# P's transposed layout: loaded from DRAM instead of turned on TensorE

## The chip, the cores and the metric

The kernel runs as one program on all 8 cores of a Trainium2 chip. Each core works on two of the 16 sequences, with all weights read by every core, and nothing is exchanged between cores. The time is device microseconds of the slowest core. The kernel before takes 183.98 us as the median of 3 runs (183.89 to 184.44).

Engines are named as the profile names them: PE is TensorE (PEld its weight loads), DVE is VectorE, ACT is ScalarE, POOL is GpSimd, SP is the engine that only issues DMAs here.

## The reference, cut to what matters

Token ids (16 x 128) pick rows of an embedding table E (32000 x 128), a matrix P (512 x 128) widens them to the model width, then one attention layer and one feed-forward layer with 4-bit weights follow.

```python
h = E[ids] @ P.T                                  # [.., 128] -> [.., 512]
h = h + attn(layernorm(h), w_in, w_out)           # q, k, v, a, g = split(x @ w_in.T, 5)
h = h + ffn(layernorm(h), gate, up, down)         # weights dequantized from 4 bits and block scales
```

## The kernel before, in words

A core has 256 tokens, as two tiles of 128. The program is written by hand for each engine: every engine runs its list in order and waits on semaphores, so the order in the source is the order on the chip.

The part that the change touches is the start, the embedding stage. P is used in two ways.

- In rows, `p_sb` [128, 4 x 128]: four blocks of 128 of P's 512 rows lie side by side, so that a partition holds a row's 128 embedding values. From these DVE sums the blocks (`p_sum`, L917), PE multiplies by 1/512 to get the mean row (`mean`, L603), and DVE subtracts it (`pc`, L919). With `pc` as weights PE multiplies each of the ten pieces of `w_in` (`fold`, L490): the product `wc` is a weight that acts on the 128 embedding values directly, with the layernorm's mean already taken out. Ten folds give ten pieces, and `make_piece` (L498) applies each to the scaled embeddings.
- In columns, `pt_sb` [128, 512]: partition = embedding value. With it `make_h` (L472) turns a tile's embeddings, already transposed in `emb_t`, into h of 128 tokens x 512, from which DVE takes mean and variance (`first_stats`, L768). `open_sum` (L478) makes the same product again later, as the start of the sum h + attention. `pt_sb` is made on the core: four transposes of 128 x 128 on PE against the identity `ident` (L600), into PSUM bank 5, and one copy on ACT (L394) from PSUM to SBUF.

The embeddings come in by two indirect DMAs of POOL (`emb<-table,rows`, L263, 128 rows of 512 bytes each), which wait for the row numbers that DVE makes (`rows_ready`, L911). DVE patches an id past the table's end (`take_last_row`, L763), PE turns each tile (`turn_emb`, L468), ACT copies it (`copy_emb`, L309), and then `make_h` follows. `keep_warm` (L464) is multiplications of zeros, 6 at the start and 2 ahead of the first fold, whose results are not used.

PE's order at the start is: two small products, 6 warming products, the last table row's spread (L595), the four transposes of P, the mean (L603), 2 warming products, `fold(0)`, `turn_emb(0)`, `turn_emb(1)`, `make_h(0)`, `make_h(1)`, `fold(1)`, `turn_embs(0..1)`, `fold(2)`, two `make_piece`, `fold(3)` and so on.

SP's queue in order: ids, `p_rows` (256 KB), piece 0 of `w_in` (512 KB), then behind `rows_ready` piece 1, then behind `pool_zero` (which POOL sets after it has issued both gathers) the scales (768 KB), piece 2, the first packed weights (384 KB), piece 3, the second packed weights, pieces 4 to 9, `w_out` (1 MB).

Of the kernel before, what the change touches and what calls it, by code (L numbers as in the profile page):

```python
# [13 lines left out]
ACT = mybir.ActivationFunctionType  # L14
AX_X = mybir.AxisListType.X

P = 128
# [7 lines left out]
KT = D // P  # L25
# [29 lines left out]


FOLD_BANK, PIECE_BANK, PIECE_BANKS = 2, 4, 3
IOTA_BANK, SPARE_BANK, LAST_BANK, PT_BANK, MEAN_BANK, EMB_BANK = 6, 0, 1, 5, 3, 4
SPARE_FIRST = 100
RATE_BANK = SUM_BANK = WARM_BANK = 7  # L60
X2_BANK, GATE_BANK = 2, 4
# [29 lines left out]
        self.wait(self.mark(instruction))  # L91


def lm_layer(nc, ids, table, p_rows, w_in, w_out, all_scales, packed, scale_parts, out):
    with ExitStack() as ctx:
        def sb(name, shape, dt):
            return ctx.enter_context(nc.sbuf_tensor(name, shape, dt))
# [1 line left out]
        def sem(name):  # L99
            return ctx.enter_context(nc.semaphore(name))  # L100
# [21 lines left out]
        p_sb = early[:, at_p:at_p + D].rearrange("p (k e) -> p k e", k=KT)  # L122
        pc = early[:, at_p + D:at_p + 2 * D].rearrange("p (k e) -> p k e", k=KT)
        pt_sb = early[:, at_p + 2 * D:at_p + 3 * D]
# [10 lines left out]
        def unit_buffer(i):  # L135
# [10 lines left out]
        ident = sb("ident", [P, P], F32)  # L146
# [24 lines left out]
        ps = ctx.enter_context(nc.psum_tensor("ps", [P, 8, W], F32))  # L171

        ids_in, p_in, scales_in, w_out_in = sem("ids_in"), sem("p_in"), sem("scales_in"), sem("w_out_in")
# [6 lines left out]
        zeros_ready, ones_ready, iota_turned, ident_ready, mask_ready, rows_ready = (  # L180
            sem("zeros_ready"), sem("ones_ready"), sem("iota_turned"), sem("ident_ready"), sem("mask_ready"),
            sem("rows_ready"))
        p_summed, p_turned, pt_copied, mean_made, pc_ready = (
            sem("p_summed"), sem("p_turned"), sem("pt_copied"), sem("mean_made"), sem("pc_ready"))
        starts_zero, norm_ready, pool_zero, pmax_ready, gmax_ready, s_up_ready, scales_scaled, parts_ready, undo_ready = (
            sem("starts_zero"), sem("norm_ready"), sem("pool_zero"), sem("pmax_ready"), sem("gmax_ready"), sem("s_up_ready"), sem("scales_scaled"),
            sem("parts_ready"), sem("undo_ready"))
# [33 lines left out]
        @block.sync  # L221
        def _(sp):
            def load_w_in(j):
                sp.dma_start(flat(w_in_sb[:, j]), w_in[j]).then_inc(w_in_in[j], 16)

            def load_packed(g):
                if g >= PACKED_SLOTS:
                    sp.wait_ge(codes_ready, g - PACKED_SLOTS + 1)
                sp.dma_start(packed_sb[:, g % PACKED_SLOTS, :], packed[g]).then_inc(packed_in[g % PACKED_SLOTS], 16)

            sp.dma_start(ids_sb[:, :], ids).then_inc(ids_in, 16)
            sp.dma_start(flat(p_sb), p_rows).then_inc(p_in, 16)
            load_w_in(0)

            sp.wait_ge(rows_ready, 1)
            load_w_in(1)
            sp.wait_ge(pool_zero, 1)
            sp.dma_start(flat(scales_sb), all_scales).then_inc(scales_in, 16)
            load_w_in(2)
            load_packed(0)  # L240
            load_w_in(3)
            load_packed(1)
            for j in range(4, N_PIECES):
                load_w_in(j)
            sp.dma_start(flat(w_out_sb), w_out).then_inc(w_out_in, 16)
            for g in range(2, GROUPS):
                load_packed(g)
            for i, (t, first, count) in enumerate(OUT_TILES):
                sp.wait_ge(out_ready, i + 1)
                sp.dma_start(out[t][:, first:first + count], h[:, t, first:first + count]).then_inc(out_stored, 16)  # L250
            sp.wait_ge(out_stored, 16 * len(OUT_TILES))
# [35 lines left out]
        def _(act):  # L287
# [102 lines left out]
            nc.scalar.dma_start(last_row[:, :], table[VOCAB - 1:VOCAB, :]).then_inc(last_in, 16)  # L390
            act.wait_ge(zeros_ready, 1)
            nc.scalar.activation(warm[:, 0:1], bias[:, 0:1], ACT.Sqrt)
            act.wait_ge(p_turned, 1)
            nc.scalar.activation(pt_sb, ps[:, PT_BANK, :], ACT.Copy).then_inc(pt_copied, 1)  # L394
            copy_wc(0)
            copy_emb(0)
            copy_emb(1)
# [63 lines left out]
        def _(pe):  # L461
# [4 lines left out]
            def turn_emb(t):  # L466
                pe.wait_ge(emb_ready, t + 1)
                nc.tensor.transpose(ps[:, EMB_BANK + t, 0:P], emb[:, t, :], ident[:, :]).then_inc(emb_turned, 1)  # L468

            def make_h(t):  # L470
                pe.wait_ge(emb_copied, t + 1)
                nc.tensor.matmul(ps[:, t, :], emb_t[:, tile_tokens(t)], pt_sb, start=True, stop=True)\  # L472
                    .then_inc(h_made, 1)
# [10 lines left out]
            def fold(i):  # L484

                pe.wait_ge(w_in_in[i], 16)
                if i >= 2:
                    pe.wait_ge(wc_copied, i - 1)
                for kt in range(KT):
                    last = nc.tensor.matmul(ps[:, FOLD_BANK + i % 2, 0:UCP], pc[:, kt, :], w_in_sb[:, i, kt, :],  # L490
                                            start=(kt == 0), stop=(kt == KT - 1))
                last.then_inc(wc_made, 1)
# [71 lines left out]
            def down(s):  # L564
# [17 lines left out]
                if s < STEPS - 1:  # L582
# [11 lines left out]
            pe.wait_ge(last_in, 16)  # L594
            nc.tensor.matmul(ps[:, LAST_BANK, 0:P], ones[0:1, :], last_row[:, :],  # L595
                             start=True, stop=True).then_inc(last_spread, 1)
            pe.wait_ge(ident_ready, 1)
            pe.wait_ge(p_in, 16)
            for kt in range(KT):
                last = nc.tensor.transpose(ps[:, PT_BANK, kt * P:(kt + 1) * P], p_sb[:, kt, :], ident[:, :])  # L600
            last.then_inc(p_turned, 1)
            pe.wait_ge(p_summed, 1)
            nc.tensor.matmul(ps[:, MEAN_BANK, 0:P], mean[:, :], p_sum[:, :], start=True, stop=True)\  # L603
                .then_inc(mean_made, 1)
            keep_warm(WARM_P)
            pe.wait_ge(pc_ready, 1)
            fold(0)
            turn_emb(0)
            pe.wait_ge(pt_copied, 1)
            turn_emb(1)  # L610
            make_h(0)
            make_h(1)
            fold(1)
# [445 lines left out]
```

## Time and profile before

| | |
|---|---|
| median of 3 runs | 183.98 us (183.89 to 184.44) |
| the profiled execution's own time | 184.83 us |
| span of its slowest core (core 4) | 183.0 us, so 1.83 us lie outside |
| spans of the 8 cores | 181.0 to 183.0 us |
| PE busy | 174.5 us (95% of the span) |
| DVE, ACT, POOL busy | 134.9, 89.6, 10.0 us |
| HBM read | 16.91 MB |
| the chain that ended last | PE 88%, DVE 6%, DMA 3% |

The page gives busy time by engine, the chain of work that ended last (followed back from the last instruction), and groups of instructions with their mean duration and what ended the idle time before them. An instruction's line is its line in the kernel. A float32 matrix product of PE shows as two instructions in the trace, so the 4 products of a fold stand as "x8"; a transpose shows as one, so the four of L600 stand as "x4". A row of the windows has, behind each engine's busy us, how many instructions it had in that window, then the granted clock (PEclk, 1.00 is full), the busy share of the DMA engines and what they moved in GB/s. "To landing" is the time from a transfer's issue to the moment its semaphore is set.

### The profile page before, as it was taken

The page shows a single profiled execution, that of the slowest core. Times are in us where ns is not written, and L with a number is a line of the kernel's source. Part 1 is how long each engine was busy: PE and PEld are TensorE (multiplying, and loading weights), DVE is VectorE, ACT ScalarE, POOL GpSimd, SP SyncE. Part 2 cuts the span into 40 slices and gives each one's busy share as a digit, 9 for nine tenths or more (in the row PEclk, how much of TensorE's full clock was granted, in tenths as well). Part 3 has the DMA queues.
Part 4 walks back from the last instruction along what each step waited for, and adds up shares of the span by engine and source line. Part 5 has one row for each costly group of instructions (what it writes and reads, how often), then busy time and mean ns, then how long its engine had stood idle before and what let it go on. Part 6 is the DMA issues. An engine that isn't in the chain of part 4 may idle for free.

```text
span 183.0 us, 3239 instructions; the slowest of 8 cores (181.0 to 183.0 us)
## 1 busy us (share of the span) xinstructions
PE 174.5 (95%) x1356; PEld 139.3 (76%) x1356; DVE 134.9 (74%) x207; ACT 89.6 (49%) x110; POOL 10.0 (5%) x19
## 2 busy tenths in 40 slices
PE   6959999999888999999999999999999999999994
PEld 3526898885368997878878787787878878787762
DVE  5317989798797999999999779597787953603113
ACT  3112559738386964747717715653561574111200
POOL 3400110010000100101001001000100000000000
PEclk9987999999999999999999999999999999999999
DMA  4889999859000343602705500700510000000003
GB/s 47 272 232 314 334 354 337 345 144 205 0 5 0 77 98 90 164 8 90 172 0 137 126 0 0 175 0 0 140 36 0 0 4 0 0 4 0 0 4 115
DMA packets 4976, 18.43 MB, mean 101 GB/s; under 512 B 705, under 2 KB 962, under 8 KB 4834
## 3 DMA queue, kind: packets, MB, share of 16 engines
q1 hardware_dynamic: 3600, 11.01, 18.9%
q0 software_dynamic: 1360, 7.21, 16.0%
q8 instruction: 11, 0.18, 0.4%
q14 instruction: 3, 0.02, 0.0%
q10 hardware_dynamic: 2, 0.00, 0.0%
HBM read 16.91 MB, written 1.31 MB: 100 GB/s over the span
## 4 chain that ended last, share of the span: by engine, by line
PE 88%; DVE 6%; DMA 3%; issue 1%; POOL 1%; ACT 0%; DVEq 0%
PE ps L551 45%; PE ps L576 23%; PE ps L490 9%; PE ps L498 4%; DMA early<-table,rows 3%; PE ps L530 2%; PE ps L472 2%; DVE w L717 1%; DVE w L722 1%; PE ps L478 1%; PE ps L514 1%; DVE stats L860 1%; POOL early L263 1%; PE ps L505 0%; PE ps L523 0%
## 5 line engine op out<-in xcount | busy, mean ns | idle before, releaser
L551 PE MATMUL ps<-x2T,w 128*128 128x256 f16 (+1 forms) x480 | 43.5, 251 | 0.6 <-DVE w L722 0.6
L551 PE MATMUL ps<-x2T,early 128*128 128x256 f16 x384 | 43.2, 273 | 0.0
L551 PEld LDWEIGHTS ps<-x2T,w 128*128 128x128 f16 x480 | 39.0, 98 | 4.6 <-DVE w L722 0.8
L551 PEld LDWEIGHTS ps<-x2T,early 128*128 128x128 f16 x384 | 37.6, 98 | 4.4
L882 DVE SCALAR_TENSOR_TENSOR region<-region,undo,ps 128x512 f32<-128x512 f32 x16 | 12.0, 747 | 24.3 <-PE ps L551 24.3
L388 ACT ACTIVATE region<-region 128x512 f16<-128x512 f32 x16 | 10.1, 631 | 33.8 <-DVE region L882 33.8
L299 ACT ACTIVATE early<-codes 128x2048 f16<-128x2048 fp8e4 x12 | 22.7, 1895 | 0.0
L299 ACT ACTIVATE w<-codes 128x2048 f16<-128x2048 fp8e4 x12 | 22.7, 1902 | 0.0
L576 PE MATMUL ps<-w,region 128*128 128x256 f16 (+1 forms) x144 | 22.1, 308 | 0.0
L576 PE MATMUL ps<-early,region 128*128 128x256 f16 (+1 forms) x144 | 21.8, 308 | 0.0
L381 ACT ACTIVATE region<-ps,undo 128x512 f32<-128x512 f32 x16 | 10.9, 682 | 22.1 <-PE ps L551 22.1
L490 PE MATMUL ps<-early 128*128 128x256 f32 x80 | 19.2, 388 | 0.3 <-DVE early L919 0.3
L576 PEld LDWEIGHTS ps<-w,region 128*128 128x128 f16 x144 | 14.1, 98 | 6.7
L576 PEld LDWEIGHTS ps<-early,region 128*128 128x128 f16 x144 | 14.1, 98 | 6.8
L490 PEld LDWEIGHTS ps<-early 128*128 128x128 f32 x80 | 15.4, 196 | 3.8 <-issue 1.0
L717 DVE TENSOR_TENSOR w<-w,scl 128x2048 f16<-128x2048 f16 x12 | 14.6, 1220 | 0.1
L722 DVE TENSOR_TENSOR early<-early,scl 128x2048 f16<-128x2048 f16 x12 | 14.7, 1222 | 0.0
L717 DVE TENSOR_TENSOR early<-early,scl 128x2048 f16<-128x2048 f16 x12 | 14.7, 1222 | 0.0
L722 DVE TENSOR_TENSOR w<-w,scl 128x2048 f16<-128x2048 f16 x12 | 14.6, 1218 | 0.0
L888 DVE TENSOR_TENSOR region<-region 128x512 f16<-128x512 f32 x16 | 11.0, 688 | 1.4 <-ACT region L388 1.4
L257 POOL DMA_DIRECT2D scl<-scale_parts x8 | 4.1, 518 | 97.4 <-DVE w L722 65.1
L498 PE MATMUL ps<-embs_t,wc 128*128 128x256 f32 x36 | 8.8, 381 | 0.0
(124 smaller groups left out, 143.4 us busy)
## 6 DMA issues: line engine op xcount, KB each, us to landing
scl<-scale_parts POOLq DMA_DIRECT2D x8, 768.0 KB, 6.0
early<-w_in SPq DMA_DIRECT2D x10, 512.0 KB, 12.2
packed_sb<-packed SPq DMA_DIRECT2D x8, 384.0 KB, 9.2
w_out_sb<-w_out SPq DMA_DIRECT2D x1, 1024.0 KB, 19.7
w<-all_scales SPq DMA_DIRECT2D x1, 768.0 KB, 7.7
scale_parts<-w POOLq DMA_DIRECT2D x1, 768.0 KB, 9.3
early<-p_rows SPq DMA_DIRECT2D x1, 256.0 KB, 4.3
out<-h SPq DMA_DIRECT2D x1, 256.0 KB, 2.1
```

Of the source, the lines that this page charges most:

```text
L257: nc.gpsimd.dma_start(scl[:, g % 2].rearrange("p s m w -> p (s m w)"), src)\
L299: nc.scalar.activation(slots[g % SLOTS][:, 1, m], src, ACT.Copy, scale=CODE_UNIT)\
L381: nc.scalar.activation(th[:, s % 2, :], ps[:, GATE_BANK + 2 * (s % 2), :], ACT.Gelu_apprx_tanh, scale=undo[:, 0:1]).then_inc(gelu_done, 1)
L388: nc.scalar.activation(inter[:, s % INTER_SLOTS, 0, :], th[:, s % 2, :], ACT.Copy).then_inc(inter_hi, 1)
L490: last = nc.tensor.matmul(ps[:, FOLD_BANK + i % 2, 0:UCP], pc[:, kt, :], w_in_sb[:, i, kt, :], start=(kt == 0), stop=(kt == KT - 1))
L498: last = nc.tensor.matmul(dst, wc[:, i % WC_SLOTS, c * P:(c + 1) * P], embs_t[:, :].rearrange("p (t s) -> p t s", t=TT), start=True, stop= ...
L551: last = nc.tensor.matmul(ps[:, GATE_BANK + 2 * b + m, i * TOK + first:i * TOK + first + count], w[:, ws, m, kt // 2, at:at + P], x2T[:, x ...
L576: last = nc.tensor.matmul(ps[:, bank, 0:count], inter[:, b, xs, at:at + P], w[:, ws, 2, i, col:col + count], start=(s == 0 and i == 0 and ...
L717: V_.tensor_tensor(by_half(slots[g % SLOTS][:, 0, m]), by_half(slots[g % SLOTS][:, 1, m]), scl[:, g % 2, 0, m, :].unsqueeze(1).broadcast_t ...
L722: V_.tensor_tensor(low, low, scl[:, g % 2, 1, m, :].unsqueeze(1).broadcast_to([P, 4, GW]), ALU.mult)\
L882: V_.scalar_tensor_tensor(th[:, b, :], th[:, b, :], undo[:, 1:2], ps[:, GATE_BANK + 2 * b + 1, :], ALU.mult, ALU.mult).then_inc(inter_read ...
L888: V_.tensor_tensor(inter[:, i, 1, :], th[:, s % 2, :], inter[:, i, 0, :], ALU.subtract)\
```

## The change

The columns of P are prepared as a further DRAM input, `p_cols` [128, 512], and SP loads it straight into `pt_sb`, behind piece 1 of `w_in` and ahead of the wait for `pool_zero` and of the scales. PE's four transposes with their two waits, ACT's copy, and the PSUM bank are gone. The wait for the identity moves to `turn_emb(0)`; the wait for ACT's copy becomes a wait for the DMA, ahead of `make_h(0)`.

```diff
-def lm_layer(nc, ids, table, p_rows, w_in, w_out, all_scales, packed, scale_parts, out):
+def lm_layer(nc, ids, table, p_rows, p_cols, w_in, w_out, all_scales, packed, scale_parts, out):
...
             sp.wait_ge(rows_ready, 1)
             load_w_in(1)
+            sp.dma_start(pt_sb, p_cols).then_inc(pt_in, 16)
             sp.wait_ge(pool_zero, 1)
             sp.dma_start(flat(scales_sb), all_scales).then_inc(scales_in, 16)
...
             nc.scalar.activation(warm[:, 0:1], bias[:, 0:1], ACT.Sqrt)
-            act.wait_ge(p_turned, 1)
-            nc.scalar.activation(pt_sb, ps[:, PT_BANK, :], ACT.Copy).then_inc(pt_copied, 1)
             copy_wc(0)
...
-            pe.wait_ge(ident_ready, 1)
-            pe.wait_ge(p_in, 16)
-            for kt in range(KT):
-                last = nc.tensor.transpose(ps[:, PT_BANK, kt * P:(kt + 1) * P], p_sb[:, kt, :], ident[:, :])
-            last.then_inc(p_turned, 1)
             pe.wait_ge(p_summed, 1)
...
             fold(0)
+            pe.wait_ge(ident_ready, 1)
             turn_emb(0)
-            pe.wait_ge(pt_copied, 1)
             turn_emb(1)
+            pe.wait_ge(pt_in, 16)
             make_h(0)
...
+        "p_cols": array(L0_tok_P).T,
```

PE's list from the warming products to `make_h`, before the change (`ps` is PSUM; `early` is the buffer in which `p_sb`, `pc`, `pt_sb`, `w_in_sb` and the embeddings all lie):

```order
L464 MATMUL ps<-zeros 128x512 x6
L595 MATMUL ps<-last_row,ones 128x128
L600 MATMUL ps<-ident,early 128x128 x4
L603 MATMUL ps<-p_sum,mean 128x128
L464 MATMUL ps<-zeros 128x512 x2
L490 MATMUL ps<-early 128x256 x4
L468 MATMUL ps<-ident,early 128x128 x2
L472 MATMUL ps<-early,emb_t 128x512 x2
```

The same place after it:

```order
L463 MATMUL ps<-zeros 128x512 x6
L594 MATMUL ps<-last_row,ones 128x128
L597 MATMUL ps<-p_sum,mean 128x128
L463 MATMUL ps<-zeros 128x512 x2
L489 MATMUL ps<-early 128x256 x4
L467 MATMUL ps<-ident,early 128x128 x2
L471 MATMUL ps<-early,emb_t 128x512 x2
```

The row of the four transposes is gone; nothing else of PE's list moves.

SP's queue of transfers at the same time, as a difference (`w<-all_scales` are the scales):

```order
 L232 DMA early<-p_rows 128x512
 L224 DMA early<-w_in 128x1024 x2
-L238 DMA w<-all_scales 128x1536
+L237 DMA early<-p_cols 128x512
+L239 DMA w<-all_scales 128x1536
 L224 DMA early<-w_in 128x1024
 L229 DMA packed_sb<-packed 128x3072
```

One transfer of 256 KB stands between the first two pieces of `w_in` and the scales; all that comes behind keeps its order.

## Rows read from the trace of the kernel before

**Rows 1.** Cores: span of each, mean granted clock of PE.

```profile
core 1: 182.1 us, clock 1.000
core 2: 181.0 us, clock 1.000
...
core 4: 183.0 us, clock 0.991
...
core 6: 182.3 us, clock 1.000
```

**Rows 2.** Chain that ended last, core 4: start us, us, what.

```profile
5.70 5.91 DMA early<-table,rows
...
12.38 3.00 PE ps L472 x4
```

**Rows 3.** Timeline of PE, core 4: start us, us, engine, line, operation, [idle before <-releaser].

```profile
6.00 0.66 PE L600 MATMUL ps<-ident,early 128*128 128x128 f32 x4
6.61 0.49 PE L603 MATMUL ps<-p_sum,mean 128*128 128x128 f32 x2
...
7.88 1.99 PE L490 MATMUL ps<-early 128*128 128x256 f32 x8 [0.35 <-DVE early L919]
...
12.08 0.30 PE L468 MATMUL ps<-ident,early 128*128 128x128 f32 x1 [1.93 <-DVE early L763]
...
17.57 1.89 PE L490 MATMUL ps<-early 128*128 128x256 f32 x8
```

**Rows 4.** Timeline of PE, core 2.

```profile
7.58 1.99 PE L490 MATMUL ps<-early 128*128 128x256 f32 x8 [0.35 <-DVE early L919]
...
11.11 0.30 PE L468 MATMUL ps<-ident,early 128*128 128x128 f32 x1 [1.43 <-DVE early L763]
...
15.34 1.99 PE L490 MATMUL ps<-early 128*128 128x256 f32 x8
```

**Rows 5.** Timeline of PE, core 6.

```profile
6.10 1.11 PE L600 MATMUL ps<-ident,early 128*128 128x128 f32 x4
7.01 0.63 PE L603 MATMUL ps<-p_sum,mean 128*128 128x128 f32 x2
...
8.42 3.78 PE L490 MATMUL ps<-early 128*128 128x256 f32 x8
...
16.85 1.90 PE L490 MATMUL ps<-early 128*128 128x256 f32 x8
```

**Rows 6.** Timeline of PE, core 1: the fold of piece 3.

```profile
20.04 1.89 PE L490 MATMUL ps<-early 128*128 128x256 f32 x8
```

**Rows 7.** Timeline of DVE, core 6: the sum over P's blocks.

```profile
5.46 1.03 DVE L917 TENSOR_REDUCE p_sum<-early 128x128 f32<-128x512 f32 x1 [1.27 <-DMA early<-p_rows]
```

**Rows 8.** Windows, core 4: busy by engine (x), PEclk, DMA share, GB/s.

```profile
12.00:13.00 1.00, 0.92 (x3) 0.62 (x4) 0.00 (x0) 0.28 (x1) 0.00 (x0) 0.84 0.95 303
13.00:14.00 1.00, 1.00 (x2) 0.37 (x2) 0.30 (x1) 0.00 (x0) 0.00 (x0) 0.50 0.94 307
```

**Rows 9.** Timeline of ACT, core 4.

```profile
6.70 0.60 ACT L394 ACTIVATE early<-ps 128x512 f32<-128x512 f32 x1 [3.93 <-PE ps L600]
```

**Rows 10.** Timeline of SP's queue, core 4.

```profile
1.64 2.60 SPq L224 DMA_DIRECT2D early<-w_in  x2
6.82 0.33 SPq L238 DMA_DIRECT2D w<-all_scales  x1
```

**Rows 11.** DMA issues of core 4: KB each, median us to landing.

```profile
early<-p_rows SPq DMA_DIRECT2D x1, 256.0 KB, 4.3
...
early<-table,rows POOLq DMA_INDIRECT x2, 5.6
```

**Rows 12.** DMA issues of core 2, window 7.1:7.3: piece 2 of `w_in`.

```profile
early<-w_in SPq DMA_DIRECT2D x1, 512.0 KB, 8.1
```

**Rows 13.** Timeline of SP's queue, core 1: the issue of piece 3.

```profile
8.09 0.60 SPq L224 DMA_DIRECT2D early<-w_in  x1
```

**Rows 14.** DMA issues of core 1, window 8.0:8.2: piece 3 of `w_in`.

```profile
early<-w_in SPq DMA_DIRECT2D x1, 512.0 KB, 11.5
```

More of the change, by code:

```diff
@@ L57 @@
 FOLD_BANK, PIECE_BANK, PIECE_BANKS = 2, 4, 3
-IOTA_BANK, SPARE_BANK, LAST_BANK, PT_BANK, MEAN_BANK, EMB_BANK = 6, 0, 1, 5, 3, 4
+IOTA_BANK, SPARE_BANK, LAST_BANK, MEAN_BANK, EMB_BANK = 6, 0, 1, 3, 4
 SPARE_FIRST = 100
@@ L182, in lm_layer @@
             sem("rows_ready"))
-        p_summed, p_turned, pt_copied, mean_made, pc_ready = (
-            sem("p_summed"), sem("p_turned"), sem("pt_copied"), sem("mean_made"), sem("pc_ready"))
+        p_summed, pt_in, mean_made, pc_ready = (
+            sem("p_summed"), sem("pt_in"), sem("mean_made"), sem("pc_ready"))
         starts_zero, norm_ready, pool_zero, pmax_ready, gmax_ready, s_up_ready, scales_scaled, parts_ready, undo_ready = (
```

## The prediction

> **What bounds the kernel now.** I read the spans of all cores first, because the metric is the slowest of eight. The eight programs are the same, yet the spans run from 181.0 us (core 2) over 182.1 and 182.3 (cores 1 and 6) to 183.0 (core 4) [rows 1]. Then I asked each core's PE timeline when `fold(2)` starts: 15.34 on core 2 [rows 4], 16.85 on core 6 [rows 5], 17.57 on core 4 [rows 3]. What is left from there to the end of the span is 165.66, 165.45 and 165.43 us. So everything behind `fold(2)` costs the same on each core within 0.25 us, PE is the bound there, and a shift of `fold(2)` goes one to one into the span. The question is only what the change does to the first 17 us.
>
> Those are not the same on all cores. There are two kinds.
>
> In the first kind (cores 2 and 4) the four transposes take 0.66 us and `fold(0)` 1.99 us [rows 3, 4]. PE is then through with `fold(0)` by 9.9 us and sits idle ahead of the second `turn_emb`, 1.43 us on core 2 and 1.93 us on core 4, until the second embedding gather has landed [rows 3, 4]; the chain of waits of core 4 says the same, with 5.91 us of the gather on it [rows 2].
>
> In the second kind (core 6 stands for six cores) the same transposes take 1.11 us and `fold(0)` 3.78 us [rows 5]. At 3.78 against 1.99 this is TensorE at the lower of its two levels, 1.2 GHz against 2.4, for nearly the whole fold. Here PE has no idle time in front of its folds, and its list is the path.
>
> Core 4 shows a third thing. After its 1.93 us of idle the granted clock goes to 0.84 and 0.50 (1.2 GHz) [rows 8], and `make_h` takes 3.00 us on the chain [rows 2]. From the second `turn_emb` to `fold(2)` it needs 17.57 - 12.08 = 5.49 us, core 2 with 1.43 us of idle and no fall needs 15.34 - 11.11 = 4.23. The fall costs 1.26 us, and it makes core 4 the slowest core.
>
> The profiled execution's own time is 184.83 us, 1.83 above its span. The median of the runs shown, 183.98, minus the same 1.83 is a span of 182.15, which is where cores 1 and 6 lie and not core 4. So I take the median as a run in which no core's clock fell back, and the profiled execution as one in which one did.
>
> **The change, part by part.**
>
> *Four transposes gone from PE.* Core 6: the transposes start at 6.10, the mean product at 7.01, so they hold 0.91 us of its list [rows 5]. They can't give all of it back: the mean product also waits for DVE's sum of P, which ends at 5.46 + 1.03 = 6.49 [rows 7]. So the mean product starts at about 6.5 and not 7.01, 0.5 us earlier, and the fold behind it as well. Where the clock rises in the middle of the fold, a rise at the same moment leaves later work ahead by what the transposes cost at full clock, 6.61 - 6.00 = 0.61 at most [rows 3]. Both come to 0.5; bounds 0 (all of it lost in a wait further on) and 0.9. Core 4: the mean product starts at 6.61 and the transposes before it end at 6.66, they overlap a wait for the same sum, and behind `fold(0)` the core waits 1.93 us for the gather anyway [rows 3]. Gain 0, whatever goes. Core 2 is the same with 1.43 us [rows 4].
>
> *The transposes as activity.* They might help to bring the clock up. On core 6 they ran, and the fold at 8.42 still ran slow [rows 5], so I cost their loss at 0; if it counted, a fold would lose up to 3.78 - 1.99 = 1.79 us. The Trainium skill (TensorE: Matmul & The Clock Gate, Part 4: PE-mode transpose) says that transposes don't count as PE work for the full clock; by that rule too the loss is 0, and core 6 agrees in so far as its fold was still slow behind them.
>
> *ACT's copy gone.* 0.60 us, with 3.93 us of idle time ahead of it [rows 9], and read only by `make_h` much later. 0. The moved wait for the identity: the identity feeds the transposes at 6.00 already [rows 3], and `turn_emb(0)` comes after `fold(0)`. 0.
>
> *One more issue on SP.* It falls between 1.64 + 2.60 = 4.24 us and the scales' issue at 6.82, where SP waits for POOL [rows 10]. 0 for SP.
>
> *The new wait, `make_h` on P's columns.* An equal transfer, `p_rows`, took 4.3 us to landing and the small gathers in the same stretch 5.6 to 5.9 [rows 2, 11]. Issued at 4.3 this lands between 8.6 and 10.2; `make_h` starts at 12.38 on core 4 [rows 2], and on core 2 not before 11.11 + 0.1 [rows 4]. Hidden by at least 0.9 us. Behind this wait would queue all of PE.
>
> *256 KB more ahead of the scales and of pieces 2 to 9.* At 303 GB/s [rows 8] that is 262,144 B / 303 = 0.87 us for everything behind it. Lower bound 0, if the DMA engines have that much idle time in between. I take 0.5, nearer the upper end, since the stream behind is dense. What is late next? Piece 2: on core 2 it is issued at 6.82 + 0.33 = 7.15 [rows 10] and lands 8.1 us later, 15.25 [rows 12], and `fold(2)` starts at 15.34 [rows 4]. No slack at all: core 2 gets 0.5 us slower, to 181.5, which the slowest of eight hides. Piece 3 on core 1: 8.09 + 11.5 = 19.6 [rows 13, 14], its fold starts at 20.04 [rows 6]. Slack 0.45. With PE 0.5 earlier the fold would want to start at 19.54 and the piece comes at 20.1. Core 1 gains nothing and stays at 182.1 to 182.2. Core 6, if its transfers are as those of core 1 or a little better, gains 0.3 to 0.5: 181.8 to 182.0.
>
> *Sum.* For the profiled execution: core 4 keeps its 183.0, so it would again take about 184.8. For a run without the fallen clock: PE -0.5 and the stream +0.5 in part, core 6 at about 181.9, core 1 at about 182.1, the slowest of eight 182.0 instead of 182.15. With 1.83 outside it comes to 183.8 us. The own range of this case is 183.45 to 184.4.
>
> **The rivals.**
>
> *The clock falls in more runs (slower).* The place is the gap of PE ahead of the second `turn_emb`. 1.43 us of idle left the clock up, 1.93 brought it down [rows 3, 4]; between these it decides. The transposes are work that stands in front of that gap and goes, up to 0.61 us [rows 3], so core 2's kind goes from 1.43 to as much as 2.0 us; and the gather that ends the gap shares the DMA engines with 256 KB more. The price is that of core 4: 183.0 in place of 182.15, so +0.85, 184.8 us. Against it: where the sum of P is late, as on core 4, the gap doesn't grow; and only two of eight cores are of this kind. For it: one core in one run is enough, and of the four times shown the profiled one (184.83) and perhaps the slowest (184.44) have it already. The Trainium skill (TensorE: Matmul & The Clock Gate, Part 1: The HAM clock gate) says that an idle TensorE is put back to half clock, which is this rival; the trace agrees with the fall on core 4. The skill (DMA: Bandwidth & Descriptors, Queues, rings and completion order) also has each DMA engine take turns between the queues with work; by that the gather doesn't wait behind the whole of the new transfer, but shares with it.
>
> *The stream has room (faster).* If the DMA engines move the 256 KB in gaps, pieces 2 and 3 keep their landings, core 1 gains its 0.45 and core 6 its 0.5, and the slowest is 181.6 to 181.7: 183.4 us.
>
> *The stream is full.* All 0.87 us arrive at piece 3: on core 1 it lands at 20.5, 0.4 behind its fold's start of before, 182.5 and a time of 184.4 us.
>
> *P's columns come late.* They would have to take over 6.9 us; each us beyond that is a us more. Nothing in the rows points to it; 185 us.
>
> **How the numbers follow.** Forecast 0.46 at 183.8; more falls of the clock 0.28 at 184.8; room in the stream 0.16 at 183.4; full stream 0.08 at 184.4; late columns 0.02. A measurement of this kernel can tell about 0.3% from no change, 183.43 to 184.53. Faster by more: 0.16 and a small part of the forecast's own range, 0.20. Slower by more: 0.28 and 0.02, 0.30. Within: 0.50. The range is 183.3 to 184.9.
>
> **What would show it.** Right: no L600 and no L394 in the new profile; on cores of the second kind the mean product at 6.1 to 6.5 instead of 7.01, `fold(0)` up to 0.5 to 0.9 us earlier; the wait of `make_h` never put down to the new transfer; the first wait for a piece of `w_in` visible at `fold(2)` or `fold(3)` on some core; scales and pieces landing 0.3 to 0.9 us later. The span minus the start of `fold(2)` still 165.4 to 165.7. Wrong: `fold(2)` on the slowest core 0.5 us or more ahead of 16.85 with no wait on DMA (the faster rival), or a granted clock of 0.50 in a window behind 12 us on one core in most runs (the slower one), or `fold(0)` slow on all eight cores (the transposes did count).

## The result, and the profile after

The change makes the kernel slower. Over 17 runs each it takes 185.81 us (184.43 to 187.59) and the kernel before 184.15 us (183.79 to 185.12). The ratio of the two is 1.0062, 95% interval 1.0039 to 1.0085; of 184.15 us that is 1.14 us. It leaves out slow executions, of the change's 17 the one of 187.59 us (over 1.5% above its fastest), which is also the one that was traced. The medians themselves lie 1.66 us apart, and why they differ from the ratio the record doesn't show; the loss is 1.1 to 1.7 us, by the way it is taken. Forecast was 183.8 us, range 183.3 to 184.9, with 0.30 on slower.

Line numbers of the new kernel on PE: L594 is the last row's spread, L597 the mean product, L463 the zeros, L489 a fold, L467 the turns of the embeddings, L471 `make_h`, L481 the turns of the scaled ones.

Spans and mean granted clock of the cores with the change, as in [rows 1]:

```profile
core 0: 181.8 us, clock 1.000
core 1: 182.0 us, clock 1.000
core 2: 185.8 us, clock 0.991
core 3: 183.8 us, clock 0.991
...
core 6: 182.7 us, clock 0.991
```

Before, one core stood at 0.991; now three do, and they are the three slowest. At least one such core is there in nearly every execution: over the 17 runs of the change, 26 of 136 cores have a mean clock of 0.993 or less, in 15 of the 17 runs. For the kernel before only the one trace shows it on this chip, one core of eight.

PE of core 2, the slowest (start us, us, engine, line, operation, idle before and releaser):

```profile
6.62 0.49 PE L597 MATMUL ps<-p_sum,mean 128*128 128x128 f32 x2 [0.67 <-DVE p_sum L912]
...
7.89 1.99 PE L489 MATMUL ps<-early 128*128 128x256 f32 x8 [0.35 <-DVE early L914]
12.27 0.32 PE L467 MATMUL ps<-ident,early 128*128 128x128 f32 x1 [2.38 <-DVE early L758]
12.82 0.47 PE L467 MATMUL ps<-ident,early 128*128 128x128 f32 x1 [0.23 <-DVE early L758]
13.09 3.30 PE L471 MATMUL ps<-early,emb_t 128*128 128x512 f32 x4
...
18.41 0.82 PE L489 MATMUL ps<-early 128*128 128x256 f32 x3
```

Its list ran `fold(0)` at full clock and then stood still for 2.38 us until DVE had the first embeddings. `make_h` behind it takes 3.30 us, on cores without a fall 1.9 to 2.2. `fold(2)` starts at 18.41, 0.84 us behind the 17.57 of the worst core before [rows 3]. The granted clock of the same core (busy by engine, then clock, DMA share, GB/s), as in [rows 8]:

```profile
12.00:13.00 1.00, 0.50 (x2) 0.32 (x2) 0.43 (x2) 0.28 (x1) 0.00 (x0) 0.71 0.92 262
13.00:14.00 1.00, 1.00 (x2) 0.50 (x2) 0.00 (x0) 0.28 (x1) 0.00 (x0) 0.50 0.85 300
...
16.00:17.00 1.00, 1.00 (x5) 0.70 (x4) 0.63 (x2) 0.29 (x1) 0.00 (x0) 1.00 1.01 289
```

0.50 is 1.2 GHz: the clock went down behind the idle time and came back between 15 and 17 us.

What did PE wait for? The DMA issues of core 2 (KB each, us to landing), as in [rows 11]:

```profile
early<-p_rows SPq DMA_DIRECT2D x1, 256.0 KB, 4.4
early<-p_cols SPq DMA_DIRECT2D x1, 256.0 KB, 8.0
...
early<-table,rows POOLq DMA_INDIRECT x2, 7.2
```

The two gathers took 7.2 us, where they took 5.6 before on the core that was slowest then. The new transfer took 8.0 us, not the 4.3 of an equal one that was first in the queue.

A core of the other kind, whose `fold(0)` runs at the lower clock (core 0):

```profile
6.11 0.80 PE L597 MATMUL ps<-p_sum,mean 128*128 128x128 f32 x2
...
7.68 3.78 PE L489 MATMUL ps<-early 128*128 128x256 f32 x8
11.25 0.63 PE L467 MATMUL ps<-ident,early 128*128 128x128 f32 x2
...
16.17 1.90 PE L489 MATMUL ps<-early 128*128 128x256 f32 x8
```

Here the transposes' time is saved: the mean product starts at 6.11 and not 7.01, `fold(0)` at 7.68 and not 8.42 [rows 5]. `fold(2)` at 16.17 lies well inside the 15.92 to 16.85 that such cores had before.

Core 2's span holds something else. `fold(2)` to the end is 185.8 - 18.41 = 167.4 us, where [rows 1, 3 to 5] gave 165.4 to 165.7, and core 3 has 183.8 - 18.14 = 165.7. The last instruction of DVE on core 2:

```profile
181.24 0.48 DVE L989 SCALAR_TENSOR_TENSOR h<-ps,undo,h 128x256 f32<-128x256 f32 x1 [0.17 <-PE ps L575]
```

It ends at 181.72, and the span ends 4.08 us later; on the seven other cores that distance is 2.14 to 2.38. So 1.8 us of this core come from the landing of the output, and this is a second place where the change costs time. From the end of that instruction to the end of the span, core 2 shows in its DMA queues (packets, MB, share of the engines; then the last transfer of the output):

```profile
q1 hardware_dynamic: 404, 0.47, 33.4%
q8 instruction: 1, 0.02, 2.2%
out<-h SPq DMA_DIRECT2D x1, 128.0 KB, 3.7
```

The same stretch of core 3:

```profile
q1 hardware_dynamic: 402, 0.46, 55.8%
out<-h SPq DMA_DIRECT2D x1, 128.0 KB, 1.9
```

The single packet of the queue that the profile calls "instruction" falls between the output's packets on core 2; on core 3 it came 3.3 us ahead of the end of that DVE instruction. What all traces together say of it stands at the end of the experiments.

### The profile page after: what moved, and what is told of

Read it like the earlier page. It is cut to its first block, busy times and chain, and to the rows that moved or that the text cites. A ratio compares the mean times of both kernels' runs of the same rounds, so it can differ in the third digit from the quotient of the medians.

```text
span 185.8 us, 3231 instructions; the slowest of 8 cores (181.8 to 185.8 us)
## 1 busy us (share of the span) xinstructions
PE 174.0 (94%) x1352; PEld 138.5 (75%) x1352; DVE 134.8 (73%) x207; ACT 89.1 (48%) x109; POOL 10.0 (5%) x19
## 3 DMA queue, kind: packets, MB, share of 16 engines
HBM read 17.17 MB, written 1.31 MB: 99 GB/s over the span
## 4 chain that ended last, share of the span: by engine, by line
PE 86%; DVE 6%; DMA 4%; issue 1%; POOL 1%; ACT 0%; DVEq 0%
PE ps L550 44%; PE ps L575 22%; PE ps L489 8%; PE ps L497 4%; DMA early<-table,rows 4%; PE ps L529 2%; PE ps L471 2%; DVE w L712 1%; DVE w L717 1%; PE ps L477 1%; PE ps L513 1%; DVE stats L855 1%; POOL early L264 1%; PE ps L504 0%; PE ps L522 0%
## 5 line engine op out<-in xcount | busy, mean ns | idle before, releaser
L489 PE MATMUL ps<-early 128*128 128x256 f32 x80 | 18.8, 382 | 0.3 <-DVE early L914 0.3
L489 PEld LDWEIGHTS ps<-early 128*128 128x128 f32 x80 | 14.9, 191 | 3.4 <-DVE early L914 0.8
L322 ACT ACTIVATE wc<-ps 128x256 f32<-128x256 f32 x10 | 3.8, 382 | 12.1 <-PE ps L489 12.1
```

## The experiments

Theory A: the 256 KB ahead of the gathers hold them back; PE, which has lost the transposes as well, idles longer ahead of the turns; the clock falls on more cores, and the slowest of eight pays for it. Rivals: the missing transposes do it alone; the transfer does it alone; late pieces of `w_in` do it; the late output does it.

The experiments ran in four groups on other chips. There the clock of every traced core also goes to 0.81 in one to four stretches, the first of which begins between 16.8 and 43 us. The kernel before is slower there as well (its median is 189.0, 189.0, 191.5 and 190.7 us in the four groups). That adds 1 to 9 us to what lies behind `fold(2)`, differently from core to core, and the times of the kernels hardly differ; where a time is missing below, there is no interval for it. What was edited lies in front of that. So each kernel is read by its cores' first 17 us, eight cores to a trace, and the end, where the output lands, for itself behind the experiments. The table has means over cores. "Gather" is the first gather's time to landing, "idle" PE's idle time from `fold(0)` to `make_h`, "falls" the cores whose four instructions of `make_h` took over 2.5 us (others 1.9 to 2.2), the last columns the start of `fold(2)`, mean core and slowest core of each trace.

| kernel | cores | gather | idle | falls | mean | slowest |
|---|---|---|---|---|---|---|
| before | 8 | 5.03 | 0.72 | 1 | 16.43 | 17.57 |
| the change | 24 | 6.79 | 1.00 | 5 | 16.69 | 18.41, 18.23, 18.37 |
| without its transfer | 24 | 5.27 | 0.58 | 0 | 16.03 | 16.71, 17.17, 16.84 |
| transfer alone | 24 | 6.60 | 0.78 | 1 | 16.24 | 17.40, 17.49, 16.78 |
| half of it alone | 8 | 5.86 | 0.44 | 0 | 16.16 | 16.77 |
| twice of it alone | 8 | 7.65 | 0.67 | 1 | 17.18 | 19.04 |
| columns behind the gathers | 16 | 5.24 | 0.59 | 0 | 16.31 | 16.79, 17.17 |
| same, scales later | 8 | 5.39 | 0.61 | 1 | 16.41 | 17.66 |
| four products in the gap | 16 | 6.72 | 0.79 | 0 | 16.50 | 17.33, 17.45 |
| piece 1 behind the gathers | 8 | 4.04 | 0.70 | 1 | 16.81 | 17.73 |

**The change again (e7_change_again, e15_change).** No edit.

> The change as it is, for a time beside the other kernels of this group. Theory A (the 256 KB ahead of the gathers delay them; with the transposes gone as well PE idles 1.9 us or more on some core and its clock falls): the first gather takes 6 us or more to landing, one to three cores fall, 184.8 to 186.0 us where the kernel before has 184.2. Theory B (the loss is in the later stages, pieces 2 and 3 of w_in or the output store): no core falls ahead of 16 us, and the loss shows as a wait behind fold(2).

> The change as it is. Both needed: fold(2) on the slowest core at 17.5 to 18.5 us, a fallen clock ahead of 16 us on one to three cores, slower than before by 0.3 to 0.8%. If late pieces of w_in were the loss: a wait for a piece in front of fold(2) or fold(3), and no fallen clock.

e7: ratio 1.0029 (1.0001 to 1.0057), slower also there. One fall, on core 6, after 2.55 us of idle; first gather 6.1 to 7.5 us; `fold(2)` on the slowest core at 18.23. e15: one fall, 18.37. Neither trace has a wait for a piece of `w_in` behind `fold(1)` that makes a core slowest: `fold(2)` comes 2.2 us behind `fold(1)` on 15 of the 16 cores, as before, and what lies behind `fold(2)` is 165.4 to 165.7 us on seven of the eight cores of the first trace. The rival of late pieces falls. The late output doesn't: e7's slowest core, core 0 with 187.5 us, has no fall and starts `fold(2)` at 16.78, but its output lands 4.23 us behind DVE's end (core 1's 3.79). The fallen core 6 comes second with 186.5 us. My Theory B for e7 had named the output store, though with no fall and a wait behind `fold(2)`. The times of e15 give no interval, so its 0.3 to 0.8% are not shown.

The fall in e15 is of another sort. PE of its core 3, and its clock:

```profile
5.38 0.54 PE L594 MATMUL ps<-last_row,ones 1*128 1x128 f32 x2
6.89 0.49 PE L597 MATMUL ps<-p_sum,mean 128*128 128x128 f32 x2 [0.97 <-DVE p_sum L912]
7.21 0.59 PE L463 MATMUL ps<-zeros 128*128 128x512 f16 x2
8.16 3.05 PE L489 MATMUL ps<-early 128*128 128x256 f32 x8 [0.35 <-DVE early L914]
12.13 0.66 PE L467 MATMUL ps<-ident,early 128*128 128x128 f32 x2 [0.93 <-DVE early L758]
13.04 3.31 PE L471 MATMUL ps<-early,emb_t 128*128 128x512 f32 x4 [0.24 <-ACT emb_t L310]
```

```profile
8.00:9.00 1.00, 0.84 (x4) 0.77 (x5) 0.10 (x1) 0.00 (x0) 0.00 (x0) 0.97 0.93 356
9.00:10.00 1.00, 1.00 (x4) 0.82 (x3) 0.00 (x0) 0.00 (x0) 0.00 (x0) 0.50 1.21 293
...
15.00:16.00 1.00, 1.00 (x3) 0.43 (x2) 0.84 (x2) 0.00 (x0) 0.00 (x0) 0.62 1.02 287
```

The clock was up early (0.54 us for L594, 0.79 on a slow core) and fell at 9 us, inside `fold(0)`. Ahead of it PE had idled 0.97 us between the last row's spread and the mean product, and 0.35 ahead of the fold. That hole is where the transposes used to stand. Then it stayed at 0.50 to beyond 15 us, with 1.17 us of further idle. So on this core the fall came before any gather, behind the hole that the transposes leave. It is one core; none of the 24 without the transfer, which have the same hole, did it.

**The change without its transfer (e1, e8, e16).** `make_h` and `open_sum` read P's rows in place of its columns.

```diff
-            sp.dma_start(pt_sb, p_cols).then_inc(pt_in, 16)
...
-            pe.wait_ge(pt_in, 16)
+            pe.wait_ge(p_in, 16)
...
-                nc.tensor.matmul(ps[:, t, :], emb_t[:, tile_tokens(t)], pt_sb, start=True, stop=True)\
+                nc.tensor.matmul(ps[:, t, :], emb_t[:, tile_tokens(t)], flat(p_sb), start=True, stop=True)\
```

> The change without its transfer: no transposes, no copy, and no load of P's columns; make_h and open_sum read P's rows in the place of its columns, so h and all behind it hold other numbers. Theory A (the 256 KB delay the gathers, and PE's longer idle lets its clock fall): the gathers land as before the change (the second by 10.3 to 11.6 us), at most one core shows a granted clock of 0.993 or less, and the time is 183.5 to 184.2 us, not slower than before. Theory B (the transposes' absence itself opens the gap of PE and costs the clock): gathers as before, but two or three cores at 0.993 or less, and 184.8 to 185.8 us as with the change.

> The change without its transfer, again (make_h and open_sum read P's rows in the place of its columns, so the numbers differ). Theory A: gathers take about 5.2 us as before, idle time ahead of the second turn stays under 1.9 us on nearly all cores, fold(2) starts 0.3 us earlier than before on average, and the time is 0.1 to 0.6 us under the kernel before. Theory B: as the change.

> The change without its transfer (make_h and open_sum read P's rows in the place of its columns). Theory A: idle under 1.8 us on nearly every core, fold(2) on the mean core at 16.0, on the slowest at 16.7 to 17.2; not slower than before. If the missing transposes were the loss by themselves: two or three falls and 0.3% or more slower.

Gathers at 5.27 us, no fall on 24 cores, `fold(2)` at 16.03 on the mean core, the earliest of all kernels, and at 17.17 or earlier on the slowest. Time: e8 1.0002 (0.9968 to 1.0036). By the starts of `fold(2)` theory A holds and the saving is real, 0.4 us against before (whose 16.43 is from one trace, 16.27 without its fallen core) and 0.2 against the transfer alone. It does not show in the time, where I had expected 0.1 to 0.6 us for e8; part of the reason is the late output, which five of these 24 cores have, e8's slowest (188.2 us) among them. e16 has no interval, so "not slower than before" is not shown there. A core with a fast `fold(0)` (e1, core 5; here L488 is the fold, L466 the turn):

```profile
7.68 1.99 PE L488 MATMUL ps<-early 128*128 128x256 f32 x8 [0.35 <-DVE early L913]
10.24 0.30 PE L466 MATMUL ps<-ident,early 128*128 128x128 f32 x1 [0.57 <-DVE early L757]
11.39 0.33 PE L466 MATMUL ps<-ident,early 128*128 128x128 f32 x1 [0.85 <-DVE early L757]
```

1.42 us of idle where core 2 of the change had 2.61. The four such cores had 0.60 to 1.44.

**The transfer alone (e2, e9, e17).** The kernel before, with the load into a spare buffer at the place of the change.

```diff
             load_w_in(1)
+            sp.dma_start(spare_pt[:, :], p_cols).then_inc(pt_in, 16)
             sp.wait_ge(pool_zero, 1)
```

> The kernel before with the new transfer alone, into a buffer that nobody reads; transposes and copy stay. Theory A: the gathers land 0.5 to 1.5 us later than before, scales and pieces too, and the time is 184.8 to 185.6 us: most of the change's loss without the change's saving. Theory B: the landings move by under 0.3 us and the time stays at 183.9 to 184.4 us.

> The transfer alone, again, with transposes and copy in place. Theory A in its first form (the transfer makes the loss by itself): 0.6 us or more above before. Theory A in its second form, which the starts of fold(2) of the first round speak for (the late gather costs little where the transposes keep PE's idle under 1.9 us, and it needs both): 0 to 0.5 us above before, and no or one core with a fallen clock. Theory B: at least 0.8 us above before.

> The transfer alone, transposes and copy in place. Theory A (both needed): first gather 6.5 to 6.8 us, at most one fall, fold(2) on the mean core at 16.1 to 16.4, within 0.3% of before. If the transfer makes the loss by itself: as the change, mean core at 16.7 to 17.0.

The first gather takes 6.60 us as with the change: the transfer causes all of its lateness. But only one of 24 cores falls, and the mean core starts `fold(2)` at 16.24. Time: e9 1.002 (0.9996 to 1.0045). e17 has one of its cores at 7.5 us for the gather and no fall. My first expectation for e2 (most of the loss by itself) failed; the second form, written for e9, held. The one fall, core 4 of e9, has 1.82 us of idle. Of the change's cores with a fast `fold(0)` four of five fell (idle 1.92 to 2.85; the fifth had 1.60), of this kernel's one of eight (0.92 to 1.82). With the transposes such a fold starts 0.3 us later (7.83 against 7.50 us, means), and the rest of the difference is that the second gathers of those few cores landed earlier here, which I can't tell from chance.

**Half and double (e11, e12).** Half of each row, and the transfer twice.

```diff
-            sp.dma_start(spare_pt[:, :], p_cols).then_inc(pt_in, 16)
+            sp.dma_start(spare_pt[:, 0:D // 2], p_cols[:, 0:D // 2]).then_inc(pt_in, 16)
```

```diff
-            sp.dma_start(spare_pt[:, :], p_cols).then_inc(pt_in, 16)
+            sp.dma_start(spare_pt[:, 0:D], p_cols).then_inc(pt_in, 16)
+            sp.dma_start(spare_pt[:, D:2 * D], p_cols).then_inc(pt_in, 16)
```

> The kernel before with half of the new transfer (128 rows of 1 KB, 128 KB) at the same place, into a buffer that nobody reads. Theory A by bytes (the gathers wait for what the queue holds in bytes): the first gather takes halfway between 5.1 us (none) and 6.7 us (256 KB), 5.7 to 6.2 us. Theory A by pieces (each of the transfer's 128 rows costs the same turn, however long it is): 6.5 to 6.9 us. Theory B (the transfer isn't what delays them): 5.1 us.

> The kernel before with the new transfer twice (2 x 256 KB) at the same place. Theory A: the first gather takes 7.8 to 8.8 us (5.1, plus twice the 1.6 of one transfer, if it hasn't started by then), and PE's idle ahead of the turns exceeds 1.9 us on each core whose fold(0) is fast, so its clock falls there. If the gathers share with the transfer rather than wait behind it, the second copy adds less than half of the first, 6.7 to 7.4 us. Theory B: 5.1 us.

The gathers, none to double (core 0 of half, core 0 of double; median of the two gathers):

```profile
spare_pt<-p_cols SPq DMA_DIRECT2D x1, 128.0 KB, 5.7
early<-table,rows POOLq DMA_INDIRECT x2, 5.2
```

```profile
spare_pt<-p_cols SPq DMA_DIRECT2D x2, 256.0 KB, 6.9
early<-table,rows POOLq DMA_INDIRECT x2, 7.4
```

First gather by KB ahead: 5.03 to 5.27 (0), 5.86 (128), 6.60 (256), 7.65 (512). Up to 256 KB it is 0.7 us for each 128 KB, so bytes decide and not the number of rows; the second 256 KB adds 1.05 us, less than the 1.3 to 1.6 of the first. The Trainium skill (DMA: Bandwidth & Descriptors, Queues, rings and completion order) says that a DMA engine takes turns between queues with work, so the small gather should share rather than wait; the measured delay, 1.3 to 1.6 us, is longer than the 0.87 us that the whole 256 KB take at 303 GB/s [rows 8], which is more waiting than I had read from that rule, and the measurement decides. My expectation of 7.8 to 8.8 for double was too high by a little, and "a fall on each core whose fold(0) is fast" could not be seen, as no core had one; the one fall, 1.75 us of idle, is on a core whose clock rose within the fold.

**The columns behind the gathers (e3, e14), and the scales behind piece 2 as well (e13).**

```diff
             load_w_in(1)
-            sp.dma_start(pt_sb, p_cols).then_inc(pt_in, 16)
             sp.wait_ge(pool_zero, 1)
+            sp.dma_start(pt_sb, p_cols).then_inc(pt_in, 16)
```

```diff
-            sp.dma_start(flat(scales_sb), all_scales).then_inc(scales_in, 16)
             load_w_in(2)
+            sp.dma_start(flat(scales_sb), all_scales).then_inc(scales_in, 16)
```

> The change with the load of P's columns issued behind the wait for POOL's two gathers, still ahead of the scales. Theory A: the gathers land as before the change (second one by 10.3 to 11.6 us); P's columns are issued at 6.8 and land at 11 to 12.5 us, so make_h may now wait for them by up to 0.5 us; time 183.7 to 184.5 us, at least 0.8 us under the change. Theory B: no change against the change, 184.9 to 185.8 us.

> The change with P's columns behind the wait for the gathers, again. Theory A: first gather 5.1 to 5.5 us to landing, time within 0.4 us of the kernel before and at least 0.8 us under the change. Theory B: as the change.

> The change with P's columns behind the wait for the gathers, and the scales (768 KB) moved behind piece 2 of w_in. With the columns there, fold(2) came 2.2 to 2.7 us behind fold(1) instead of 2.2, a wait for piece 2. Theory A: gathers land as before the change (5.1 us), fold(2) comes 2.2 us behind fold(1) on all cores, fold(2) on the slowest core at 16.2 to 16.8 us, and the time is 0.2 to 0.8 us under the kernel before; it is 0.3 us over it if DVE's maximum of the scales (at 15.6 to 17 us) now waits for them and holds up what follows. Theory B: no change against the change.

Placed there, the transfer leaves the gathers alone (5.24 us), and none of 16 cores falls. But `fold(2)` of the mean core, 16.31, is no earlier than an unfallen core's before: now piece 2 is waited for. e3, core 2:

```profile
15.72 0.62 PE L481 MATMUL ps<-ident,early 128*128 128x128 f32 x2
16.70 1.56 PE L489 MATMUL ps<-early 128*128 128x256 f32 x6 [0.36 <-DMA early<-w_in]
```

Time: e3 1.004 (0.9983 to 1.0096), so the 0.8 us under the change that I expected are not shown. With the scales later (e13) the wait for piece 2 is gone (2.19 us from `fold(1)` to `fold(2)` on unfallen cores), but on core 7 the columns themselves came last:

```profile
9.82 0.47 PE L467 MATMUL ps<-ident,early 128*128 128x128 f32 x2
12.11 3.53 PE L471 MATMUL ps<-early,emb_t 128*128 128x512 f32 x4 [1.82 <-DMA early<-p_cols]
```

Both gathers were in by 10 us, and PE waited 1.82 us for the columns; its clock fell. In e14 the columns were already waited for on three of eight cores, by 0.66 to 0.95 us; core 4:

```profile
11.81 1.98 PE L471 MATMUL ps<-early,emb_t 128*128 128x512 f32 x4 [0.95 <-DMA early<-p_cols]
```

e14 and e13 have no interval for their times, and e13's `fold(2)` on the slowest core, 17.66, missed the 16.2 to 16.8 that I expected. So this place trades the gather's wait for the columns' own. No gain is shown.

**Piece 1 behind the gathers (e10).** The columns stay ahead, 512 KB go behind.

```diff
-            load_w_in(1)
             sp.dma_start(pt_sb, p_cols).then_inc(pt_in, 16)
             sp.wait_ge(pool_zero, 1)
+            load_w_in(1)
```

> The change, with piece 1 of w_in (512 KB) moved behind the wait for POOL's gathers and P's columns (256 KB) left ahead of it: the gathers now share with 256 KB less than before the change and 512 KB less than with it. Theory A: the gathers take 4 to 4.8 us to landing, no core falls, and the time is 183.0 to 183.9 us, under before, unless fold(1) waits for piece 1 (issued at 6.8, needed at 12.6 to 14), which it may by up to 0.5 us. Theory B: as the change or worse, since pieces come later still.

Gathers at 4.04 us, the fifth point that they follow how much SP has issued ahead of and beside them. One core falls, where I had expected none: core 4, behind 1.89 us of idle. But all later pieces land later, e.g. on core 0:

```profile
17.32 1.99 PE L489 MATMUL ps<-early 128*128 128x256 f32 x8 [1.72 <-DMA early<-w_in]
```

The wait that I had expected at `fold(1)` came at `fold(2)`, up to 1.8 us, and the time is that of before, 1.0001 (0.9973 to 1.0028), where I had expected it to be faster.

**Four products of zeros in the gap (e4, e18).**

```diff
             turn_emb(0)
+            keep_warm(WARM_GAP)
             turn_emb(1)
```

> The change with four more products of zeros on PE between the two turns of the embeddings, where it idles (0.22 us each at full clock, 0.43 at half). Theory A with the clock as its larger part: no core or one with a granted clock of 0.993 or less, the slowest cores lose their fall (1.0 to 1.3 us each), and the time is 184.3 to 184.9 us, though a core whose clock is still low in fold(0) pays up to 0.9 us more. If the lateness of the gather alone is the loss, and the clock none of it: 185.3 us or more.

> The change with four more products of zeros between the two turns of the embeddings. Theory A: no fall, make_h at full clock on all cores (1.9 us), fold(2) on the slowest core at 17.3 or less, and a time under the change by 0.5 us or more on the same chip. If the gather's lateness alone was the loss: no gain.

No fall on 16 cores, six of them with a fast `fold(0)`. e18, core 5, has the latest gather of all, and PE idles 2.22 us in two parts with the products in between:

```profile
7.88 1.99 PE L489 MATMUL ps<-early 128*128 128x256 f32 x8 [0.35 <-DVE early L915]
11.45 0.30 PE L467 MATMUL ps<-ident,early 128*128 128x128 f32 x1 [1.58 <-DVE early L759]
11.59 1.03 PE L463 MATMUL ps<-zeros 128*128 128x512 f16 x4
13.26 0.33 PE L467 MATMUL ps<-ident,early 128*128 128x128 f32 x1 [0.64 <-DVE early L759]
13.42 1.89 PE L471 MATMUL ps<-early,emb_t 128*128 128x512 f32 x4
```

`make_h` at 1.89 us: the clock stayed up, and `fold(2)` came at 17.34, 4.08 us behind the second turn, where the fallen cores 2 and 3 of the change need 5.59 and 5.51. It is 0.8 to 1.1 us ahead of four of the change's five fallen cores (18.14 to 18.41; the fifth, core 6 of the first trace, had early gathers and came at 17.09), though its second turn is at least 0.4 us later than theirs on cores 2 and 3. A mean core without a fall starts `fold(2)` at 16.33 with the change, so of the 1.8 to 2.1 us that the four are late the fall is the larger part. The slowest core of e18, 17.45, is 0.15 us above what I had expected. The gain of 0.5 us in the time that I had expected is not shown: these groups have no interval for it.

**The late output, over all traces.** On 132 of the 144 cores the end of the last DVE instruction lies 2.1 to 2.4 us ahead of the span's end, on the other 12 it is 3.5 to 4.5. The one packet in the queue "instruction" near the end parts them without exception: on the 12 it comes 0.6 to 1.6 us behind the end of that instruction, on the 132 it comes 2.8 to 4.1 us ahead of it.

| kernels | cores | late output | packet ahead of DVE's end, others |
|---|---|---|---|
| transposes in place (before, e2, e9, e17, e11, e12) | 48 | 0 | 3.2 to 4.1 us |
| four products of zeros more, no transposes (e4, e18) | 16 | 0 | 3.8 to 4.0 us |
| neither (the change, e7, e15, e1, e8, e16, e3, e14, e13, e10) | 80 | 12 | 2.8 to 3.5 us |

So it is not bound to the transfer. It goes with the four products gone from PE's list: without them the packet mostly comes about 0.5 us later, and on 12 of 80 cores it comes later still, among the output's; with four products of zeros put in elsewhere it is as before. By traces that is seven of ten against none of eight. That the packet delays the output, and why it slips by 4 us on some cores, is inferred from their coming together and no run tests it. In five of the seven traces such a core is the slowest, or level with it (core 2 of the change, e7, e8, e14, e10).

## Why the prediction was wrong

One mechanism that came true stood there as the first rival, with a chance of 0.28; the late output stood nowhere. The forecast failed by these steps.

- **"256 KB more ahead of the scales and of pieces 2 to 9".** This term put the whole price of the transfer behind the scales. The gathers run at the same time and were left out of the sum; they stood in the rival alone ("shares the DMA engines with 256 KB more"). They are the path on every core whose `fold(0)` is fast. Measured: the first gather takes 6.79 us instead of 5.03, or of 5.27 without the transfer, so 1.5 to 1.8 us come from it. Pieces 2 and 3, to which I gave 0.5 us, made no core of the change slowest.
- **"Core 4 keeps its 183.0".** Three of the four cores of this sort that fell went from `fold(2)` at 17.57 to 18.14, 18.23 and 18.41 (the fourth has 17.09). The term was 0 and should have been +0.6 to +0.8.
- **"everything behind `fold(2)` costs the same on each core within 0.25 us".** The change was taken to act on the first 17 us alone, so the end of the kernel was put at nothing. On core 2 it is 167.4 us and not 165.4 to 165.7: the output lands 1.8 us later. This was on 12 of 80 cores without the transposes and on none of 64 with them or with as many other products. At such a share a run of eight has at least one in 1 - 0.85^8 = 73% of cases (an estimate).
- **"I take the median as a run in which no core's clock fell back".** For the kernel before this fits its times, of which three of 17 are above 184.5, where a fall was priced at 184.8; the one fall in eight traced cores alone wouldn't tell it from the change. For the change it didn't hold: 5 of 24 traced cores, 26 of 136 by the mean clock. At one core in five, a run of eight is without any in 0.8^8 = 17% of cases; 2 of 17 were. I had counted two early cores of eight and weighed the gap on one.
- **The price of a fall** was 1.26 us, a little too low: second turn to `fold(2)` is 5.59 us on core 2 and 5.51 on core 3 now, 4.04 to 4.08 on cores without one (core 3 of e2, 11.37 to 15.41; core 1 of the change, 12.47 to 16.55), so 1.4 to 1.5. The core 2 of before that it was taken against starts `fold(2)` 2.38 us behind `fold(1)` and not 2.18. The rival's +0.85 for the time is nearer the measured +1.14 than the forecast is, but partly by luck: the later gather and the late output were not in it.
- **"Between these it decides" (1.43 and 1.93 us of idle).** On nine of the ten cores that fell in all traces the idle time from `fold(0)` to `make_h` was 1.75 us or more. But no single number holds: e15's core fell with 1.17 after a hole of 0.97 earlier, and e18's kept its clock with 2.22 in two parts.
- **"The transposes as activity ... I cost their loss at 0".** For the rise of the clock that stands: cores whose fold ran slow did so with and without them. For its fall it missed the hole that they leave on a core that is already fast and whose sum of P is late (e15, core 3). The Trainium skill (TensorE: Matmul & The Clock Gate, Part 4: PE-mode transpose) says that transposes don't count as work for the full clock. By that the hole was there before as well; one core can't tell whether it was.
- **"Hidden by at least 0.9 us".** The columns were issued behind piece 1, at 4.28, and took 5.5 to 8.0 us in the three traces, landing at 9.8 to 12.3 and not 8.6 to 10.2. `make_h` didn't wait only because the gathers were as late. e13 shows the wait when they are not, 1.82 us. The equal transfer from which I took 4.3 us had only the 1 KB of ids ahead of it in its queue.
- **Four transposes gone, -0.5 us.** Right within its bounds: on cores with a slow `fold(0)` it starts at 8.02 on the mean core, 8.42 before, and `fold(2)` without the transfer is earlier by 0.2 to 0.4. No wait in the traces of the change is put down to ACT's copy or the SP issue, as said. But the four instructions were priced by their time alone; what their absence does at the end of the kernel is the step above.

Open is how the loss divides. In eight of the 17 runs of the change the slowest core (183.1 to 185.0 us) has a mean clock of 0.995 or more, three of them 1.000, where the cores without a fall of the kernel before end by 182.3. A core with a whole fall in its record is the slowest in the other nine. For the eight the late output fits, with its 1.1 to 2.4 us on top of 181.5 to 182.5; a clock that had not risen yet, which the record shows as 1.00 too [rows 1, 5], is the other candidate. Only one execution of the 17 was traced, and it has a late output on its slowest core. So the fall of the clock and the late output are shown as causes of the loss on that core, 0.84 us of it ahead of `fold(2)` against the worst core before and 1.8 at the end, and not how much of the median each of them makes. Open too is how much of the time each half of the change costs: in e7's group the change is at 1.0029 of the kernel before and e8, e9 and e10 at 1.0001 to 1.0020, with intervals that overlap, and only the starts of `fold(2)` and the ends of the spans speak for it.

No version here is shown to beat the kernel before. By the start of `fold(2)` the one thing that would is the saving without the transfer, but there the late output is as frequent, and P's columns have to come from somewhere.

## What to carry to other kernels

A transfer added to SP's queue delayed small transfers on POOL's by 1.3 to 1.6 us: look at what lands while a new transfer moves, above all at gathers that an engine already waits for, and not only at what stands behind it in its own queue. Take a transfer's time from one in the same place of the queue; here 256 KB took 2.8 to 4.8 us near its head and 5.5 to 8.0 behind another. Work taken from an engine ahead of a wait becomes idle time, and on TensorE that idle time can cost more than the work did (0.5 us saved, 1.4 to 1.5 for a fall); with a metric that is the slowest of eight cores, a fall on one core in five is in nearly every run. And compare the end of the kernel too, even where only the start was edited: here a list of PE shorter by four products went with an output that landed 1.1 to 2.4 us later on one core in seven.

## What the runs showed of the hardware that I had not expected

- Whatever the kernel, `fold(0)` ran at full clock on 30 of 144 traced cores and wholly or partly at 1.2 GHz on the others; which cores it is changes from run to run, and the record of the granted clock says 1.00 for both. Only durations show it (1.99 us against 2.6 to 3.8).
- The first gather's 64 KB take 4.04, 5.1, 5.86, 6.60 and 7.65 us to landing with 256, 512, 640, 768 and 1024 KB issued beside and ahead of it behind piece 0.
- The span ends 2.1 to 2.4 us behind the last DVE instruction, and 3.5 to 4.5 us behind it on 12 of 80 cores of the kernels without the transposes or products in their place. On exactly these 12 a packet of the queue "instruction" comes among those of the output.
- A clock of 0.81 in one to four stretches on every traced core of the other chips, and on none of the 16 of the first.
